# Two-layer graph attention: the selected features of layer 1 as two scaled float16 parts in place of three bfloat16 parts

### Which function is being tuned?

```python
def layer0(x, adj, W, a_src, a_dst):          # h = relu(layernorm(x)) goes in
    h = jnp.einsum('bnf,of->bno', x, W)
    e = leaky_relu((h @ a_src)[:, :, None] + (h @ a_dst)[:, None, :], 0.2)
    e = jnp.where(adj == 0, -1e9, e)
    return jnp.einsum('bij,bjo->bio', softmax(e, -1), h)

def layer1(x, adj, W, b, a):                  # H = 4 heads of c = 64
    f = (jnp.einsum('bni,oi->bno', x, W) + b).reshape(B, N, H, c)
    s_src = jnp.einsum('bnhc,hc->bnh', f, a[:, :c])
    s_dst = jnp.einsum('bnhc,hc->bnh', f, a[:, c:])
    logits = leaky_relu(s_src[:, :, None, :] + s_dst[:, None, :, :], 0.2)
    logits = jnp.where(adj[..., None] == 1, logits, -9e15)
    return jnp.einsum('bijh,bjhc->bihc', softmax(logits, 2), f).reshape(B, N, H * c)

x = x + layer0(relu(layernorm(x)), adj, ...)
x = x + layer1(relu(layernorm(x)), adj, ...)  # x: (8, 2048, 256) float32, adj: (8, 2048, 2048) int32
```

### Which lines change?

Layer 1's selected features Sw become two float16 parts: the product is scaled by a factor that each head has and by 2^11, the high part is the product times 2^-11 in float16, and the low part is the rest. Sv is made in the same way. VectorE makes the product for Sw and all four parts; GpSimd makes only the product for Sv, and ScalarE none of the parts. All products on TensorE for layer 1 are 130 columns wide. The eight sums (four row blocks, S and N) lie as eight blocks of 130 columns, three to a bank; ScalarE moves them in two instructions, not three, and GpSimd scales all low parts and adds them to the high ones in one instruction each. The rest of the diff renames semaphores, places the buffers, and waits on one semaphore for both kinds of parts.

```diff
     CF = C + 1
-    NS, NN = 3 * CF, 2 * CF
+    NP = 2 * CF
+    BLOCKS = 2 * CH
+    PER_BANK = 512 // NP
...
-        Sw = sb("Sw", [P, NJ, H, 3, CF], bf16)
+        Sw = sb("Sw", [P, NJ, H, 2, CF], fp16)
         Sv = sb("Sv", [P, NJ, H, 2, CF], fp16)
...
-        S_AT = ((0, 0), (0, NS), (1, 0), (2, 0))
-        N_AT = ((1, NS), (1, NS + NN), (2, NS), (2, NS + NN))
+        S_AT, N_AT = [[(b // PER_BANK, b % PER_BANK * NP) for b in range(first, first + CH)] for first in (0, CH)]
...
 
-                wait_alone(pool, S["exp_ready"], 4 * ph)
-                pool.tensor_tensor(v[1][:, :, :], v[1][:, :, :],
-                                   scale[:, :].unsqueeze(1).to_broadcast([P, NJ, H]), ALU.mult)
-                pool.tensor_tensor(Rs[:, :, :], R[:, 0:H, :].rearrange("p u j -> p j u"),
-                                   scale_inv[:, :].unsqueeze(1).to_broadcast([P, NJ, H]), ALU.mult)\
-                    .then_inc(S["scaled"], 1)
-                wait_alone(pool, S["scaled"], ph)
-
-
-
-                def raw_of(t):
-                    return S1[:, CH * t:CH * t + CH, :].rearrange("p j (h e) -> p (j h) e", h=H)[:, :, 0:CF]
-
-                def rest(t):
-                    high = Sv[:, CH * t:CH * t + CH, :, 0, :].rearrange("p j h e -> p (j h) e")
-                    wait_alone(pool, S["n_high"], NC * (ph - 1) + (t + 1))
-                    pool.tensor_tensor(raw_of(t), raw_of(t), high, ALU.subtract).then_inc(S["n_rest"], 1)
-
                 for t in range(NC):
-                    wait_alone(pool, S["s_made"], NC * (ph - 1) + (t + 1))
-                    vs = v[1][:, CH * t:CH * t + CH, :].rearrange("p j h -> p (j h)").unsqueeze(2)
-                    pool.tensor_tensor(raw_of(t), raw_of(t), vs.to_broadcast([P, CH * H, CF]), ALU.mult)\
-                        .then_inc(S["n_made"], 1)
-                    if t:
-                        rest(t - 1)
-                rest(NC - 1)
+                    js = slice(CH * t, CH * t + CH)
+                    raw = S1[:, js, :].rearrange("p j (h e) -> p (j h) e", h=H)[:, :, 0:CF]
+                    by_v = v_big[:, js, :].rearrange("p j h -> p (j h)").unsqueeze(2).to_broadcast([P, CH * H, CF])
+                    wait_alone(pool, S["part_made"], 3 * (NC * (ph - 1) + t) + 1)
+                    pool.tensor_tensor(raw, raw, by_v, ALU.mult).then_inc(S["product_made"], 1)
...
-                        ns, nn = numS[:, :, 0:CF], numN[:, :, 0:CF]
+                        ns, nn = num[:, 0:CH, 0:CF], num[:, CH:BLOCKS, 0:CF]
 
                         def done(i):
 
-                            wait_alone(pool, S["b_sum"], 6 * g + (i + 1))
+                            wait_alone(pool, S["b_sum"], 5 * g + (i + 1))
 
                         wait_alone(pool, S["b_moved"], g + 2)
                         if h == 0:
                             wait_alone(pool, S["mean_added"], n - (NC - 1))
-                        low = numN[:, :, CF:2 * CF]
-                        pool.tensor_scalar(low, low, 1 / LOW, None, ALU.mult)
-                        pool.tensor_tensor(ns, ns, numS[:, :, CF:2 * CF], ALU.add).then_inc(S["b_sum"], 1)
+                        high, low = num[:, :, 0:CF], num[:, :, CF:NP]
+                        pool.tensor_scalar(low, low, 1 / LOW, None, ALU.mult).then_inc(S["b_sum"], 1)
                         done(0)
-                        pool.tensor_tensor(nn, nn, low, ALU.add)
-                        pool.tensor_tensor(ns, ns, numS[:, :, 2 * CF:3 * CF], ALU.add).then_inc(S["b_sum"], 1)
+                        pool.tensor_tensor(high, high, low, ALU.add).then_inc(S["b_sum"], 1)
                         done(1)
-                        r_rows = Rs[:, :, :].rearrange("p (c k) h -> p c k h", k=CH)[:, c, :, h:h + 1]
+                        r_rows = R[:, h, CH * c:CH * c + CH].unsqueeze(2)
                         pool.tensor_tensor(nn, nn, r_rows.to_broadcast([P, CH, CF]), ALU.mult)\
                             .then_inc(S["b_sum"], 1)
                         done(2)
@@ -485,8 +463,8 @@
                         pool.tensor_scalar(denB[:, :], ns[:, :, C], TINY, None, ALU.max).then_inc(S["b_sum"], 1)
                         done(4)
                         pool.tensor_tensor(denB[:, :], denB[:, :], minus_one[:, :], ALU.pow)\
-                            .then_inc(S["b_sum"], 1)
-                        done(5)
+                            .then_inc(S["b_rec"], 1)
+                        wait_alone(pool, S["b_rec"], g + 1)
                         pool.tensor_tensor(ns[:, :, 0:C], ns[:, :, 0:C],
                                            denB[:, :].unsqueeze(2).to_broadcast([P, CH, C]), ALU.mult)\
                             .then_inc(S["b_den"], 1)
...
-                    if L == 1:
-                        nc.scalar.activation(wv[:, :, :], dd[1][:, :, :], ACT.Exp)
+                    if L == 0:
+                        nc.scalar.activation(v[0][:, :, :], dd[0][:, :, :], ACT.Exp, scale=LEAKY)\
+                            .then_inc(S["exp_ready"], 1)
+                    else:
+                        nc.scalar.activation(v[1][:, :, :], dd[1][:, :, :], ACT.Exp, scale=LEAKY)
+                        nc.scalar.activation(wv[:, :, :], dd[1][:, :, :], ACT.Exp).then_inc(S["exp_ready"], 1)
+                        act.wait_ge(S["x2_ready"], H * NC * (ph - 1) + 1)
...
-                def low(t):
-
-                    act.wait_ge(S["n_rest"], NC * (ph - 1) + (t + 1))
-                    nc.scalar.activation(Sv[:, CH * t:CH * t + CH, :, 1, :].rearrange("p j h e -> p (j h) e"),
-                                         S1[:, CH * t:CH * t + CH, :]
-                                         .rearrange("p j (h e) -> p (j h) e", h=H)[:, :, 0:CF],
-                                         ACT.Copy, scale=LOW).then_inc(S["sv_ready"], 1)
 
...
-                        nc.scalar.activation(numS[:, 0:2, :].rearrange("p k e -> p (k e)"), acc[:, 0, 0:2 * NS],
-                                             ACT.Copy)
-                        nc.scalar.activation(numS[:, 2:4, :], acc[:, 1:3, 0:NS], ACT.Copy)
-                        nc.scalar.activation(numN.rearrange("p (b k) e -> p b (k e)", b=2),
-                                             acc[:, 1:3, NS:NS + 2 * NN], ACT.Copy).then_inc(S["b_moved"], 1)
+                        full = PER_BANK * (BLOCKS // PER_BANK)
+                        nc.scalar.activation(num[:, 0:full, :].rearrange("p (b k) e -> p b (k e)", k=PER_BANK),
+                                             acc[:, 0:BLOCKS // PER_BANK, 0:PER_BANK * NP], ACT.Copy)
+                        nc.scalar.activation(num[:, full:BLOCKS, :].rearrange("p k e -> p (k e)"),
+                                             acc[:, BLOCKS // PER_BANK, 0:(BLOCKS - full) * NP], ACT.Copy)\
+                            .then_inc(S["b_moved"], 1)
...
-                                nc.tensor.matmul(acc[:, bank, col:col + NS],
+                                nc.tensor.matmul(acc[:, bank, col:col + NP],
                                                  bits[:, g % BRING, 1, jj // 2, of_pair(jj % 2, k * P, P)],
                                                  Sw[:, j, h, :, :].rearrange("p a e -> p (a e)"),
                                                  start=j == 0 and col == 0, stop=j == NJ - 1, skip_group_check=True)
                             for k in range(CH):
                                 bank, col = N_AT[k]
-                                last = nc.tensor.matmul(acc[:, bank, col:col + NN],
+                                last = nc.tensor.matmul(acc[:, bank, col:col + NP],
                                                         bits[:, g % BRING, 0, jj // 2, of_pair(jj % 2, k * P, P)],
                                                         Sv[:, j, h, :, :].rearrange("p a e -> p (a e)"),
-                                                        start=False, stop=j == NJ - 1, skip_group_check=True)
+                                                               start=j == 0 and col == 0, stop=j == NJ - 1,
+                                                        skip_group_check=True)
                         last.then_inc(S["bits_free"], 1)
...
-                def split_features(t, halves=(0, 1)):
+                def enlarge():
+
+                    dve.wait_ge(S["exp_ready"], 4 * ph - 1)
+                    scale_b = scale[:, :].unsqueeze(1).to_broadcast([P, NJ, H])
+                    nc.vector.tensor_tensor(wv_big[:, :, :], wv[:, :, :], scale_b, ALU.mult)
+                    nc.vector.tensor_tensor(v_big[:, :, :], v[1][:, :, :], scale_b, ALU.mult)\
+                        .then_inc(S["scaled"], 1)
+                    dve.wait_ge(S["ones_ready"], ph)
+                    dve.wait_ge(S["scaled"], ph)
+                    dve.wait_ge(S["x2_ready"], H * NC * (ph - 1) + 1)
+
+                def multiply(t):
+
+                    js = slice(CH * t, CH * t + CH)
+                    raw = S1[:, js, :].rearrange("p j (h e) -> p (j h) e", h=H)[:, :, 0:CF]
```

(110 more changed lines are left out.)

### What does the profiler show before the change?

How to read it: one execution, slowest core, us unless ns; L and a number is a source line. 1 busy time by engine, 2 the same in 40 slices (tenths; PEclk the granted TensorE clock), 3 DMA queues, 4 the chain that set the end, 5 groups by cost and what they waited for, 6 DMA issues and landing times. The chain is left out here.

```text
span 2748.5 us, 56773 instructions
## 1 busy us (share of the span) xinstructions
PE 2470.7 (90%) x22198; PEld 2235.5 (81%) x22198; DVE 2024.0 (74%) x3326; ACT 1629.2 (59%) x3066; POOL 1394.1 (51%) x1757
## 2 busy tenths in 40 slices
PE   5987999979998899979999799997999979994786
PEld 4775999869997799958998599986999769993786
DVE  1558777587767777787776877759777677777896
ACT  4026666566656666656666666657666566662664
POOL 2113555545554455554555445554555445554576
PEclk9998999989999899989999899998999989997899
DMA  6641344224433144322433224421344214201010
GB/s 126 80 61 24 56 71 69 43 36 66 66 55 55 24 70 70 47 51 32 70 66 55 47 40 79 73 47 28 67 69 58 51 25 63 51 13 24 26 38 16
DMA packets 196585, 145.16 MB, mean 53 GB/s; under 512 B 142944, under 2 KB 144096, under 8 KB 196320
## 3 DMA queue, kind: packets, MB, share of 16 engines
q1 hardware_dynamic: 177888, 107.98, 16.6%
q0 software_dynamic: 18432, 33.56, 14.9%
HBM read 191.50 MB, written 50.66 MB: 88 GB/s over the span
## 5 line engine op out<-in xcount | busy, mean ns | idle before, releaser
L656 ACT ACTIVATE shared<-Rb,w 128x512 int8<-128x512 f32 x1728 | 1078.3, 719 | 306.0 <-DVE shared L1122 305.9
L839 PE MATMUL accA<-S,shared 128*128 128x257 f32 x4096 | 970.6, 390 | 40.4 <-DVE shared L1050 36.7
L858 PE MATMUL accB<-Sw,shared 128*128 128x195 bf16 x7680 | 966.1, 248 | 14.3 <-DVE shared L1126 12.2
L839 PEld LDWEIGHTS accA<-S,shared 128*128 128x128 f32 x4096 | 769.3, 194 | 145.3 <-DVE shared L1050 45.0
L864 PE MATMUL accB<-Sv,shared 128*128 128x130 f16 x7680 | 755.6, 221 | 0.0
L1050 DVE SCALAR_TENSOR_TENSOR shared<-Rb,w,mask 128x512 f32<-128x512 f32 x512 | 435.2, 864 | 356.2 <-PE accA L839 342.2
L858 PEld LDWEIGHTS accB<-Sw,shared 128*128 128x128 fp8e4 x7680 | 635.6, 98 | 57.9 <-issue 17.4
L864 PEld LDWEIGHTS accB<-Sv,shared 128*128 128x128 fp8e4 x7680 | 570.4, 98 | 0.0
L473 POOL TENSOR_SCALAR shared<-shared 128x260 f32<-128x260 f32 x128 | 142.5, 1113 | 606.1 <-ACT shared L698 603.2
L1122 DVE TENSOR_TENSOR shared<-shared,mask 128x512 uint32<-128x512 uint32 x432 | 335.2, 776 | 130.0 <-ACT shared L656 87.3
L1126 DVE TENSOR_TENSOR shared<-shared,mask 128x512 uint32<-128x512 uint32 x512 | 394.1, 770 | 10.4
(11 more groups left out here) (106 smaller groups left out, 2394.3 us busy)
## 6 DMA issues: line engine op xcount, KB each, us to landing
Rb<-R_dram SPq DMA_DIRECT2D x152, 256.0 KB, 3.5
adj_bytes<-in_adj POOLq DMA_DIRECT2D x128, 256.0 KB, 5.2
xb<-in_x SPq DMA_DIRECT2D x32, 512.0 KB, 4.0
out<-xb SPq DMA_DIRECT2D x32, 512.0 KB, 2.8
mask<-adj_bytes SPq DMA_TRANSPOSE x128, 4.4
shared<-in_W SPq DMA_DIRECT2D x2, 256.0 KB, 2.9
R_dram<-R_rows SPq DMA_DIRECT2D x8, 32.0 KB, 1.8
a_cols<-in_a SPq DMA_DIRECT2D x8, 0.2 KB, 10.9
```

The costliest lines, as they stand in the source:

```text
L656: last = nc.scalar.activation(cmp[:, slot, jj // 2, of_pair(jj % 2, 0, CI)], Rb[:, h, :], ACT.Sign, bias=w[1][:, JG * g + jj, h:h + 1], sc ...
L839: last = nc.tensor.matmul(accA[:, k, 0:F + 1], tiles[:, j % RING, k * P:(k + 1) * P], S0[:, j, 0:F + 1], start=j == 0, stop=j == NJ - 1)
L858: nc.tensor.matmul(acc[:, bank, col:col + NS], bits[:, g % BRING, 1, jj // 2, of_pair(jj % 2, k * P, P)], Sw[:, j, h, :, :].rearrange("p a ...
```

### How long did it take before?

| what | us |
|---|---|
| median of 3 runs | 2749.26 (2748.63 to 2749.80) |
| span of the profiled execution | 2748.5 |
| TensorE busy | 2470.7 (90%) |
| VectorE busy | 2024.0 (74%) |
| ScalarE busy | 1629.2 (59%) |
| GpSimd busy | 1394.1 (51%) |

### Did it help?

Faster: a run takes 8.2% less time than it did.

The kernel after takes 2524.72 us (median of 4 runs, 2517.81 to 2525.43) against 2748.95 us before: a ratio of 0.918 (0.917 to 0.920), 224 us less. The span of the profiled execution went from 2748.5 to 2523.7 us.

A forecast was written before the change was run, and what follows sets the result against it. The prediction took TensorE to bound the chunks with both layers. Savings of 176 us there, 40 us in the features and 8 us in the last phase sum to 224 us, so 2525 us was expected, range 2495 to 2575.

The forecast's parts named there:

- TensorE's columns: In chunks with both layers, each selected-bit product narrows and takes 27 ns less: 7.0 us a chunk, 196 us in 28.
- The discount on it: In chunks with both layers, new waits at the layer norm and two compares take off a tenth, leaving 176 us.
- no sizeable term: GpSimd's final additions have as many elements, moved in fewer instructions, so they add nothing sizeable to the forecast.
- Features: Stage of features: fewer VectorE casts and products, GpSimd's work halved; 5 us less per phase, 40 us in eight.
- the second reason: Stage of features: GpSimd's work on the same data is halved; ops overlapping with it are stretched to 2.85 us.
- Last phase's chunks: Last phase: TensorE is busy only 143.9 of 188 us, so of 28 us less work perhaps 8 show.
- The way to a slower kernel: VectorE, stretched by GpSimd and waiting for compares, becomes the bound: 66 us a chunk, kernel about 2765 us; slower 0.02.

### Why was the prediction right?

The forecast was 2525 us, and the kernel took 2524.7. That close a hit is partly luck: two of its terms were off by some 20 us, in opposite directions, and one step, that GpSimd's final additions have no part in it, was wrong.

**Main cause: TensorE's columns.** The forecast said that TensorE bounds the chunks in which both layers run, and that each product of the selected bits would take 27 ns less, 196 us in 28 chunks. The step is right: with the narrow products alone (in 15 of the 16 column blocks, one run), all else as before, the kernel fell from 2748 to 2628 us, and with all of the change except them it took 2665. The traces of before and after give 29 ns for a product (eight products in 0.453 us, 0.569 before), so the full saving would be 256 x 28 x 29 ns = 208 us. The Trainium skill's page "TensorE: Matmul & The Clock Gate", section "Back-to-back issue gap", gives N/2.4 + 2.5 ns for a single product of N columns at the full clock. An estimate from that figure is 57 ns for 130 columns and 84 for 195, and the traces agree, with 56 and 85 ns at a granted clock of 0.99. The same section gives about 81 ns for a stream of weight loads and products of 128 columns; here such a stream ran at 56, so for this kernel the measurement decides against that figure.

**The discount on it was too small.** The forecast took off a tenth for new waits and left 176 us; 158 were measured (each group of four chunks went from 262.1 to 239.5 us). In these stages TensorE's busy time fell by 199 us, and its time without a product rose by 41, where the discount had 20. It named the right place: chunks 2 to 4 open with VectorE's work on the layer norm and on two compares. There TensorE waited 40.6 us in the kernel after for VectorE's bits (2.9 before). With most of one of VectorE's addition steps left out in these chunks, the kernel after took 26.6 us less, and the kernel before took the same (ratio 1.000, 0.999 to 1.001). So that work was hidden behind TensorE and no longer is.

**The wrong step: "no sizeable term" for GpSimd's final additions.** The forecast counted elements on an engine that is busy half the time and found nothing. But ScalarE can't empty the sums of a head until GpSimd has finished the head before, and TensorE can't start the next head until they are empty. Before the change TensorE was slow enough to hide this; with the narrow products alone it waited 21.9 us for the move in the chunks of the seven phases with both layers. The change also merges GpSimd's scaling and adding into two instructions of 520 elements. With these cut up again, and ScalarE's move cut from two instructions into three (the move went from 1.08 to 1.14 us), GpSimd's chain went from 8.5 to 9.4 us on average (9.2 before the change), and the kernel after rose by 41 us, to 2565.6. About half of what the chunks with both layers lost there was waiting; the other half is time in which TensorE was busy for longer, with the granted clock at half for 37.5 us beside ten of the longer waits. The two gains belong together: narrow products alone gave 120 us and everything else alone 83, together 203, and the whole change gave 224.

**Features: forecast 40 us, measured 60.** The forecast gave 5 us for each of eight stages; the seven with both layers lost 7.1 each, the last 10.7. The direction and the reasons were right: VectorE works through this stage without a pause, one cast in each four blocks is gone (4 x 0.70 = 2.8 us a stage), and GpSimd has half as many instructions beside it. What remains of the 7.1 us, 4.3, is more than the 2.2 that the forecast left for the second reason. A VectorE instruction takes 2.85 us in place of 1.24 while GpSimd's product runs. With that product moved to VectorE all of its instructions took 1.24 and 0.70 us, each stage of features was 1.5 us shorter, and the kernel took 2517.5 us. Giving this product to GpSimd, a part of the change, thus gains nothing against giving it to VectorE: it costs 12 us in the eight stages of features, of which some 3 come back in the chunks; the 7 us between the whole times are not clear of noise. The Trainium skill's page "SBUF — State Buffer", section "SBUF: two separate sides", says that GpSimd and a VectorE instruction with two SBUF inputs take turns on a shared pair of interfaces, the later one blocked until the first is done. The trace agrees: VectorE's instruction was on record from 1114.60 us, GpSimd's ended at 1116.35, and VectorE's ended 1.10 us after it. The last stage gained 3.6 us more than the others because VectorE's first four compares behind it took 5.51 us before, beside two subtractions of GpSimd that the change removes, and 1.67 after.

**Last phase's chunks: forecast 8 us, measured 6.** VectorE was the busier engine there, and TensorE's 19 us less hardly show, as forecast. Even with the wide products back the whole last phase took the same 249.8 us, so the rest of the change is enough for its gain; the narrow products alone gave 3.1 us there.

**The way to a slower kernel**, VectorE taking over as the bound, did not come: its busy time in four chunks with both layers stayed at 197 us (195 before) of 239, and only its uneven start of a chunk shows.

### What carries over to other kernels?

Where an engine is busy all the time in a stage, a shorter instruction on it brings most of what it saves (here 158 of 208 us), until the next chain through the same buffer comes to its limit (here a head's products, ScalarE's move, GpSimd's additions, the next move); so measure the length of that chain against the new time per turn, however idle its engines are on average. And look at the granted clock beside the waits: with GpSimd's additions cut up again, the waits were only half of what the chunks lost. Work that was free behind the bound has a price once the bound has moved: 27 us for additions that cost nothing before. And giving work to GpSimd beside a busy VectorE is to be priced with what it adds to VectorE's instructions; here VectorE alone made the stage shorter.

### What did the runs show of the hardware that was not expected?

A GpSimd product of 128x1040 float32 (2.3 us) held up a VectorE instruction of the same size until GpSimd was done, by 1.6 us, more than the 1.24 us in which VectorE makes the product itself. Float8 weights loaded anew for each product of 130 columns didn't keep TensorE from starting a product every 56 ns at a granted clock of 0.99, though each load shows 98 ns in the trace; the loads overlap with their neighbours. With GpSimd's additions cut up, the granted clock fell to 0.5 beside ten of 17 waits of TensorE of 1.9 to 3.8 us in the middle of its chunks (37.5 us in all); in the kernel after, beside one of 21 waits of 1.4 to 1.9 us.
